# Chunk 6 of an attention and FP4 feed-forward block: gate and up in the maxima banks, its quantisation on VectorE, the half-sum copied by ScalarE

## The diff under test

Gate and up of chunk 6 are made in the four last key tiles of step 30, in the `mx` banks, and ScalarE only takes the tanh. GpSimd has no more part in chunk 6's products and second quantisation; VectorE does all four tiles, in two halves. ScalarE makes the copy of the first half's sum, in the first key tile of the second half. The turn of `attn` and the output product of the first half come one and two key tiles earlier.

```diff
@@ misc: the ring's places for gate and up
-                if here in places:
+                if here in places and c < LAST:
...
@@ order of the mx banks
-        for key in ([("N", STEPS - 1, 0), ...
+        for key in ([("G", LAST - 1, t) for t in range(QT)] + [("N", STEPS - 1, 0), ...
@@ tensor
-            def gate_up(t):
+            def gate_up(f, t):
...
+                    if i == STEPS - 2 and kt >= QT:
+                        gate_up(LAST - 1, kt - QT)
...
+                    if h == 1 and kt == 2:
+                        half_a_turn(0)
                     if h == 1 and kt == 3:
-                        half_a_turn(0)
-                    if h == 1 and kt == 5:
                         half_out(0)
@@ scalar
+            def tanh_of(f, t):
+                act.wait_ge(s_mxf, MN[("G", f, t)] + 1)
...
+                nc.scalar.activation(th[:, t, :], mxbank(("G", f, t))[:, 0:FF], ACT.Tanh, scale=0.5).then_inc(e_th, 1)
...
+                        if i == STEPS - 2 and kt > QT and idx == 1:
+                            tanh_of(LAST - 1, kt - QT - 1)
...
                     if h == 0 and kt == 0:
+                        tanh_of(LAST - 1, QT - 1)
                         o_out(STEPS - 2)
+                    if h == 1 and kt == 0:
+                        act.wait_ge(s_pv, 8 * STEPS)
+                        act.wait_ge(s_full, RN[("N", STEPS - 2)] + 1)
+                        put(osb[:, 0:HQ], o_ps[:, 0:HQ]).then_inc(e_osb, 1)
@@ gpsimd
                     normed(NG * c + 1)
+                    if c == LAST:
+                        normed(NG * c + 2)
+                        continue
@@ vector
-            def gated(f, t, n):
...
-            def gated_last(t):
+            def gated(f, t):
+                n = QT * (f - LAST + 1) + t + 1
+                dve.wait_ge(e_th, n)
+                dve.wait_ge(s_mxf, MN[("G", f, t)] + 1)
...
-            gated(LAST - 1, 2, 1)
-            h_power(0, s_hq0, QT * (LAST - 1) + 1, QT * (LAST - 1) + 1)
+            gated(LAST - 1, 0)
+            gated(LAST - 1, 1)
+            h_half(LAST - 1, 0, 1)
+            gated(LAST - 1, 2)
+            gated(LAST - 1, 3)
             n_recip(STEPS - 2)
-            h_power(1, s_hq0, QT * (LAST - 1) + 2, QT * (LAST - 1) + 2)
-            gated(LAST - 1, 3, 2)
-            h_half(LAST - 1, 1, 1)
+            h_half(LAST - 1, 1, 2)
...
-            def o_first():
-                dve.wait_ge(s_pv, 8 * STEPS)
-                dve.wait_ge(s_full, RN[("N", STEPS - 2)] + 1)
-                v.tensor_copy(osb[:, 0:HQ], o_ps[:, 0:HQ]).then_inc(e_osb, 1)
...
-            gated_last(0)
             half_mod(1)
             half_quant(1)
-            gated_last(1)
-            h_half(LAST, 0, 2)
+            gated(LAST, 0)
+            gated(LAST, 1)
+            h_half(LAST, 0, 3)
```

More of the change, by code:

```diff
@@ L206, in adaln_block @@
         s_res, s_out = sem("result"), sem("out_written")
-        e_h2, e_xq0, e_xq1, e_xq2, e_xq, e_tg, e_hh, e_hq0, e_hmg, e_hq1, e_hq2, e_hq = (
-            sem("tail_" + n) for n in ("h2", "xn", "up", "round", "xq", "gate_half", "h", "h_xn", "h_magic", "h_up", "h_round", "h_q"))
+        e_h2, e_xq0, e_xq1, e_xq2, e_xq, e_tg, e_hq0, e_hmg, e_hq1, e_hq2, e_hq = (
+            sem("tail_" + n) for n in ("h2", "xn", "up", "round", "xq", "gate_half", "h_xn", "h_magic", "h_up", "h_round", "h_q"))
         e_an, e_ah, e_xb, e_osb, e_rden, e_osb1, e_th = (
@@ L277, in adaln_block @@
             RN[key] = len(RN)
-        for key in ([("N", STEPS - 1, 0), ("T1", LAST, 0), ("O", LAST, 0), ("N", STEPS - 1, 1), ("O", LAST, 1)]
+        for key in ([("G", LAST - 1, t) for t in range(QT)] + [("N", STEPS - 1, 0), ("T1", LAST, 0), ("O", LAST, 0), ("N", STEPS - 1, 1), ("O", LAST, 1)]
                     + [("G", LAST, t) for t in range(QT)] + [("down", LAST, h) for h in range(2)]):
@@ L619, in widen @@
                 times(ps[:, 0:FF], xqT[:, t * P:(t + 1) * P], w[:, :]).then_inc(s_full, 1)
-            def gate_up(t):
-                ps = mxfree(("G", LAST, t))
-                pe.wait_ge(s_emp, RN[("T2", LAST, t // 2)] + 1)
+            def gate_up(f, t):
+                ps = mxfree(("G", f, t))
+                pe.wait_ge(s_emp, RN[("T2", LAST, t // 2) if f == LAST else ("T2", f)] + 1)
                 for n, w in enumerate((wgT, wuT)):
@@ L633, in h_turn @@
                 else:
-                    pe.wait_ge(s_hq, QT * f + 2)
-                    pe.wait_ge(e_hq, 1)
+                    pe.wait_ge(e_hq, 2)
                 cols = FR if m == FT - 1 else P
@@ L723, in _ @@
             x_turn(("T2", LAST, 0), e_xq, 1, range(2))
-            gate_up(0)
-            gate_up(1)
+            gate_up(LAST, 0)
+            gate_up(LAST, 1)
             for m in range(FT):
@@ L729, in _ @@
             down(LAST - 1)
-            gate_up(2)
-            gate_up(3)
+            gate_up(LAST, 2)
+            gate_up(LAST, 3)
             for h in range(2):
-                pe.wait_ge(e_hq, h + 2)
+                pe.wait_ge(e_hq, h + 3)
                 for n in range(2):
@@ L891, in _, with x_out @@
             act.wait_ge(s_qw, 64)
+            def x_out(h):
+                put(xqT[:, h * HQ:(h + 1) * HQ], full(("T2", LAST, h))[:, h * HQ:(h + 1) * HQ]).then_inc(s_emp, 1)
+            def tanh_of(f, t):
+                act.wait_ge(s_mxf, MN[("G", f, t)] + 1)
+                if t == 0:
+                    act.wait_ge(s_hq, QT * (LAST - 1))
+                    if f == LAST:
+                        act.wait_ge(e_hq, 2)
+                nc.scalar.activation(th[:, t, :], mxbank(("G", f, t))[:, 0:FF], ACT.Tanh, scale=0.5).then_inc(e_th, 1)
             for i in range(STEPS - 1):
@@ L918, in _ @@
             put(attnT[:, HQ:CH], full(("T1", LAST, 1))[:, 0:HQ]).then_inc(s_emp, 1)
[L920 to L929, removed]
             x_out(0)
-            tanh_of(0)
-            tanh_of(1)
+            tanh_of(LAST, 0)
+            tanh_of(LAST, 1)
             for m in range(FT):
@@ L937, in _ @@
             y_out(LAST - 1)
-            tanh_of(2)
-            tanh_of(3)
+            tanh_of(LAST, 2)
+            tanh_of(LAST, 3)
             for h in range(2):
@@ L1141, in _ @@
                         h_scaled(t, 2 * f + 1)
-                    if f < LAST - 1:
-                        gated(f, 2, QT * f + 3)
+                    gated(f, 2, QT * f + 3)
                     h_step(0, QT * f + 1)
                     h_rounded(0, QT * f + 1, QT * f + 1, RN[("hT", f - 1, FT - 1)] + 1 if f > 0 else 0)
-                    if f < LAST - 1:
-                        gated(f, 3, QT * f + 4)
+                    gated(f, 3, QT * f + 4)
                     normed(NG * c + 2)
@@ L1150, in _ @@
                     h_rounded(1, QT * f + 2, QT * f + 2, 0)
-                    for t in (2, 3) if f < LAST - 1 else ():
+                    for t in (2, 3):
                         h_scaled(t, 2 * f + 2)
-                    for t in (2, 3) if f < LAST - 1 else ():
+                    for t in (2, 3):
                         h_step(t, QT * f + t + 1)
@@ L1356, in h_half @@
                                 hsc[:, bl].unsqueeze(2).to_broadcast([P, 2 * FB, 16]), ALU.mult).then_inc(e_hq, 1)
-            def gated(f, t, n):
-                dve.wait_ge(s_emp, RN[("gate", f, t)] + 1)
-                v.scalar_tensor_tensor(out=tg[:, t, :], in0=th[:, t, :], scalar=1.0, in1=gc[:, t, :], op0=ALU.add, op1=ALU.mult).then_inc(e_tg, 1)
-                dve.wait_ge(e_tg, n)
-                dve.wait_ge(s_emp, RN[("up", f, t)] + 1)
-                v.tensor_tensor(hh[:, quarter(t)], tg[:, t, :], uc[:, t, :], ALU.mult).then_inc(e_hh, 1)
-                h_max(t, e_hh, n)
-            def gated_last(t):
[L1369 to L1373, removed]
+            def gated(f, t):
+                n = QT * (f - LAST + 1) + t + 1
+                dve.wait_ge(e_th, n)
+                dve.wait_ge(s_mxf, MN[("G", f, t)] + 1)
+                if f < LAST and t == 0:
+                    dve.wait_ge(s_hq, QT * f)
+                ps = mxbank(("G", f, t))
+                v.scalar_tensor_tensor(out=tg[:, t, :], in0=th[:, t, :], scalar=1.0, in1=ps[:, 0:FF], op0=ALU.add, op1=ALU.mult).then_inc(e_tg, 1)
+                dve.wait_ge(e_tg, n)
                 v.scalar_tensor_tensor(out=hh[:, quarter(t)], in0=tg[:, t, :], scalar=0.5, in1=ps[:, 512:512 + FF], op0=ALU.mult, op1=ALU.mult)\
                     .then_inc(s_mxe, 1)
-                h_max(t, s_mxe, MN[("G", LAST, t)] + 1)
+                h_max(t, s_mxe, MN[("G", f, t)] + 1)
             def side(i, kt, at):
@@ L1426, in side @@
                         a_power(slice(0, QT * P), s_xq0, c, c)
+                if 1 <= c < LAST:
                     places = ((2, 5, 0), (2, 7, 0), (3, 2, 0), (3, 4, 1))
@@ L1523, in half_quant @@
                                 asc[:, blks].unsqueeze(2).to_broadcast([P, 2 * XB, 16]), ALU.mult).then_inc(e_xq, 1)
-            o_first()
             half_norm(0)
@@ L1534, in _ @@
```

(12 more changed lines are left out.)

## The program it belongs to

```python
sa, ca, ga, sb, cb, gb = split(silu(c) @ wmod)          # (ga, gb kept at least 0.25 in size)
h = layernorm(x) * (1 + ca) + sa
q, k, v = heads(h @ Wq.T), heads(h @ Wk.T + bk), heads(h @ Wv.T)
a = merge(softmax(q @ k.T * scale) @ v)
x = x + ga * (a @ Wo.T + bo)
h = layernorm(x) * (1 + cb) + sb
gate, up = fp4(h) @ fp4(w_gate).T, fp4(h) @ fp4(w_up).T  # 128 -> 352
x = x + gb * (fp4(silu(gate) * up) @ fp4(w_down).T)      # 352 -> 128
```

## The kernel as it stood

| | before |
|---|---|
| time, median of 3 | 912.82 us (912.15 to 913.28) |
| the profiled execution's own time | 911.97 us |
| its span in the profile | 910.2 us |
| TensorE (PE) busy | 834.5 us, 92% |
| VectorE (DVE) busy | 752.9 us, 83% |
| ScalarE (ACT) busy | 661.4 us, 73% |
| GpSimd (POOL) busy | 378.1 us, 42% |
| chain that ended last | PE 72%, DVE 18%, ACT 6% |

### Profiler output for the unedited kernel

One profiled execution on the slowest core, in us unless ns is written; L12 is line 12 of the kernel. 1 busy time (PEld: TensorE's weight loads), 2 busy tenths in 40 slices (PEclk: granted clock), 3 DMA queues, 4 the chain that ended last, 5 costly groups with the idle time before them and its releaser, 6 DMA issues.

```text
span 910.2 us, 14140 instructions
## 1 busy us (share of the span) xinstructions
PE 834.5 (92%) x5050; PEld 337.7 (37%) x5050; DVE 752.9 (83%) x1010; ACT 661.4 (73%) x1311; POOL 378.1 (42%) x386
## 2 busy tenths in 40 slices
PE   5599899999999999999999999999999999999865
PEld 3243333333333433334333433334333433343334
DVE  6497997888898789897898789897898789885566
ACT  6017677878877787887887787877877787778731
POOL 2001152144574438534664448334653358163400
PEclk9559999999999999999999999999999999999986
DMA  3900300041113000122113000221110000000000
GB/s 119 283 13 2 117 25 13 24 129 48 36 48 105 25 24 25 51 80 47 48 48 105 14 24 26 74 56 36 48 48 13 14 24 25 2 1 25 1 1 23
DMA packets 33228, 42.53 MB, mean 47 GB/s; under 512 B 3908, under 2 KB 18696, under 8 KB 33160
## 3 DMA queue, kind: packets, MB, share of 16 engines
q1 hardware_dynamic: 33160, 41.65, 15.6%
HBM read 22.24 MB, written 18.87 MB: 45 GB/s over the span
## 4 chain that ended last, share of the span: by engine, by line
PE 72%; DVE 18%; ACT 6%; issue 2%; DMA 1%; SPq 0%; POOL 0%; DVEq 0%; ACTq 0%
PE ring L504 27%; PE o_ps L411 24%; DVE nm L1225 10%; PE ring L411 10%; PE ring L408 5%; ACT prob L898 4%; PE mx L467 4%; ACT osb L751 1%; PE mx L411 1%; DMA kparts<-prob 1%; PE ring L528 1%; DVE hsc L1325 1%; DVE hmax L1320 1%; DVE hinv L1328 0%; DMA kop<-kparts 0%
## 5 line engine op out<-in xcount | busy, mean ns | idle before, releaser
L1225 DVE TENSOR_REDUCE nm<-mx 128x1 f32<-128x1024 f32 x512 | 613.6, 1216 | 113.3 <-PE mx L467 108.0
L898 ACT ACTIVATE prob<-ring 128x512 f32<-128x512 f32 x992 | 529.6, 602 | 114.4 <-PE ring L504 110.0
L467 PE MATMUL mx<-kop,qop 62*128 62x512 f32 x1024 | 396.7, 466 | 17.7 <-DMA kop<-kparts 8.6
L504 PE MATMUL ring<-qop,kop 64*128 64x512 f32 x992 | 374.2, 452 | 14.6 <-ACT prob L898 12.3
L411 PE MATMUL o_ps<-prob,vst 128*9 128x512 f32 (+1 forms) x2112 | 271.0, 585 | 15.3 <-ACT osb L751 10.1
L504 PEld LDWEIGHTS ring<-qop,kop 64*128 64x128 f32 x992 | 163.2, 185 | 278.4 <-ACT prob L898 234.0
L467 PEld LDWEIGHTS mx<-kop,qop 62*128 62x128 f32 x1024 | 170.6, 191 | 52.4 <-DVE nm L1225 36.4
L411 PEld LDWEIGHTS o_ps<-prob,vst 128*9 128x9 f32 x2112 | 32.2, 88 | 91.5 <-ACT prob L898 48.5
L1063 POOL TENSOR_TENSOR attn<-nsb,rden 128x128 f32<-128x128 f32 x31 | 12.7, 409 | 109.4 <-DVE rden L1240 109.4
L1076 POOL TENSOR_SCALAR tg<-gc 128x352 f32<-128x352 f32 x26 | 36.3, 1397 | 23.8 <-DVE gc L1333 23.8
L751 ACT ACTIVATE shift<-ring 32x128 f32<-32x128 f32 x32 | 8.6, 268 | 41.4 <-PE ring L408 41.0
(11 more groups left out here) (181 smaller groups left out, 781.2 us busy)
## 6 DMA issues: line engine op xcount, KB each, us to landing
qop<-qparts SPq DMA_DIRECT2D x64, 128.0 KB, 3.8
kop<-kparts SPq DMA_DIRECT2D x32, 256.0 KB, 3.9
kparts<-parts SPq DMA_DIRECT2D x14, 512.0 KB, 3.7
qparts<-parts SPq DMA_DIRECT2D x14, 512.0 KB, 4.7
xin<-in_L_attn_x SPq DMA_DIRECT2D x8, 256.0 KB, 3.4
qop<-shift SPq DMA_DIRECT2D x128, 4.0 KB
xres<-in_L_attn_x SPq DMA_DIRECT2D x8, 256.0 KB, 2.8
out<-res SPq DMA_DIRECT2D x7, 256.0 KB, 2.5
```

The source lines that it names most:

```text
L467: last = nc.tensor.matmul(mxbank(("mx", u))[:, half * 512:(half + 1) * 512], qop[rows, 2 * g + v, q * P:(q + 1) * P].bitcast(F32R), kop[ro ...
L504: nc.tensor.matmul(free(("st", i, kt, idx))[:, :], kop[at:at + SROWS, 2 * g + r // 2, kt * P:(kt + 1) * P].bitcast(F32R), qop[at:at + SROW ...
L898: nc.scalar.activation(prob[:, kt % 2, head(i, kt, idx), :], ps[:, :], ACT.Exp, scale=SCALE).then_inc(s_emp, 1)
L1225: v.tensor_reduce(nm[:, j % 2, col:col + 1], mxbank(("mx", u))[:, :], AX_X, ALU.max, negate=True).then_inc(s_mxe, 1)
```

## Timing with the edit

| | before | after |
|---|---|---|
| time, median of 4 | 912.76 us (912.15 to 913.28) | 903.85 us (903.28 to 904.17) |
| the profiled execution's own time | 911.97 us | 904.05 us |
| its span | 910.2 us | 902.3 us |

What follows compares the result with a forecast made beforehand. The prediction took TensorE and ScalarE to run nearly level until TensorE stops, with one serial chain behind. Its terms, -3.4 - 0.8 - 1.0 + 0.6 = -4.6 us against 912.8, gave 908.2 us, 8 times in 10 between 906.0 and 910.6.

Steps and rivals of the forecast that it cites:

- TensorE's stop before the last 256 queries: Between the last step's two halves: TensorE idles 3.85 us for VectorE's copy of `o_ps`; removing this gives back 3.4 us.
- The slow groups behind the stop: Weighted products after the stop, 1.04 us instead of 0.62: about 1.4 us gained, 0.6 given back to ScalarE's pace, 0.8 net.
- the wait at the next turn: At the earlier turn of `attn`: VectorE, doing both halves of chunk 6, ends near 855.5 us, so TensorE loses 0.6 us.
- Gate and up: Chunk 6's eight products leave the ring and their copies, two leaving the last step: 1 us gained from shorter ScalarE work.
- Everything behind is one serial chain and shifts along: The stretch behind the terms priced before it: claimed to move earlier as a whole, with no gain or loss of its own.
- The way to the other side: Strongest counter-case: VectorE's two halves of chunk 6 end 5 us later, TensorE stands at the earlier turn, slow groups return: 914 us.
- GpSimd's idling keeps VectorE undisturbed: During VectorE's quantisation of both halves of chunk 6: GpSimd, idle, does not disturb VectorE; no size of its own given.

## Review

### Why the prediction was right in direction and half the size

**The main cause, as forecast: TensorE's stop before the last 256 queries is gone.** In the kernel before, TensorE stood 3.85 us for VectorE's copy of the first half's weighted sum, which was queued behind VectorE's quantisation of chunk 6. With ScalarE making that copy, and nothing else changed, the kernel took 907.85 us against 913.03: 5.2 of the 8.9 us. The traces show 4.25 us of it, 3.49 of stop and 0.76 behind it; the profiled execution of the kernel before was faster than each of the ten runs that 913.03 is the median of. In the change two parts remove the same stop: with the copy put back on VectorE, in the kernel after, the stop was 0.76 us and the time 904.38 us. The forecast priced the stop at 3.4 us; the traces show 3.85 becoming 0.36, that is 3.5 us.

**The slow groups behind the stop and the wait at the next turn, mis-sized.** The forecast took 1.4 us for TensorE's groups at lower clock behind the stop, of which its rows show one group with 0.42 us; it gave 0.6 back to ScalarE's pace, and took off another 0.6 for an expected wait at the turn (transposition) of `attn`: 0.2 us gained. The second half of the last step (its last 256 queries) went from 10.25 to 8.87 us: 1.4 us. Of this 1.13 us are the slow groups: with the turn and the output product at their old places in the kernel after, the first two key tiles took 2.59 us against 3.72 before, and the rest 6.53 us in both, so that nothing was given back to ScalarE's pace. The other 0.25 us are the earlier places, which the forecast did not price. The 0.6 us of wait did not come either. VectorE was done with chunk 6 at 854.20 us, not at 855.5, since the second tanh came 1 us before the time that the forecast took for it, and it waited 1.12 us for TensorE. But the price was too high for the forecast's own time too: at 855.5 us VectorE would have been only 0.2 us later than it was at its next work, which it began at 855.32 us.

The windows' view shows the clock of this stretch, kernel before (columns: stretch and its length; PE, PEld, DVE, ACT and POOL busy; granted clock; DMA share and GB/s):

```profile
854.00:863.00 9.00, 5.15 (x47) 1.95 (x40) 4.76 (x9) 3.43 (x8) 0.00 (x0) 0.81 0.00 0
```

and the kernel after:

```profile
854.00:863.00 9.00, 8.42 (x88) 3.89 (x88) 3.94 (x14) 7.51 (x15) 0.72 (x1) 1.00 0.01 3
```

The granted clock was 0.81 on average over the stop and what follows it, and 1.00 without the stop. Of the two levels, 1.2 and 2.4 GHz, TensorE was at the lower one after 3.85 us of idling, and stayed at the upper one through an idling of 0.36 or 0.76 us. The Trainium skill ("TensorE: Matmul & The Clock Gate", section "Part 1: The HAM clock gate") says that a monitor halves the array's clock when it has been idle; the trace agrees, with 1.04 us against 0.62 us for one and the same group.

**Gate and up, about right.** The forecast gave 1.0 us to their move out of the ring, from shorter ScalarE work, with two of the eight products gone from the last step. The first half ended 1.24 us earlier in the trace, start-up difference taken out: 0.27 us by the first group of the last step, and 0.97 us in its first half. The figure is steady: from the first score product of step 30 to the last product of the first half it is 37.65 to 37.66 us in the four kernels without the move, and 36.38 to 36.41 us in the four with it. No run made the move alone, so whether the shorter ScalarE work is the reason was not tested. With ScalarE's copy and VectorE's new order, but gate and up where they were, the kernel took 905.54 us; the full change took 903.85 us, so the move, VectorE's whole quantisation and the earlier places are together worth about 1.7 us (905.50 to 905.86 against 903.28 to 904.17, from different sets of runs; 1.2 us by the ratios); the traces show it as 1.2 us before the copy and 0.6 us behind it.

**"Everything behind is one serial chain and shifts along", wrong.** This is the step that cost the most. The diff also reorders VectorE's work behind the second half: the normalisation and quantisation now come before the gated product of tile 0. The forecast read that stretch as unchanged. In it VectorE had stood 3.11 us for a tanh, with 5 us of work behind that needed no tanh, and from there it ran to its last quantisation without a pause. The order alone, on the kernel before, brought 910.53 us against 913.03, 2.5 us; undone in the kernel after, it cost 1.9 us (2.2 us in the trace), and the wait of 3.11 us returned. In the traces the tail, from the last weighted product to the last addition, takes 38.7 us in all kernels with the old order and 36.3 to 36.5 us in all with the new one.

Sum: the forecast was 3.4 + 0.2 + 1.0 + 0 = 4.6 us; the traces give 3.5 + 1.4 + 1.2 + 2.2 = 8.3 us, less 0.4 us by which the after trace started late. So the forecast misses 2.2 us in the tail, 1.2 us in the second half and 0.3 us elsewhere, which with the late start taken off is 3.3 of the 4.3 us; the other 1.0 us by which the medians differ more than the profiled executions is not located.

**The way to the other side** (VectorE 5 us late, the stop moved to the earlier turn of `attn`, the slow groups back) did not come, and it was tested only in part. With ScalarE's copy alone VectorE was as late as before, and TensorE stood 0.32 us at the turn, with no slow group, but the turn was at its old place. From that trace the earlier turn would have stood some 1.6 us, by estimate: its place would have been near 857.2 us, and VectorE released it at 858.85.

### What to carry to other kernels

Read the order of each engine's program around a change, not only the work that moves: an in-order engine that stands at one item holds all that is behind it, and a swap of two items in the diff can be worth as much as the part that gives the change its name. When one engine waits for another, look at what is queued ahead of the releasing instruction; to move that instruction, or to finish the queue earlier, gains nearly the whole wait, and doing both adds little. An item that a change puts ahead of such an instruction can bring a new wait: in the kernel after TensorE waits 0.70 us for another copy of ScalarE's, behind a tanh that the change put there, though no run tested that cause. A stop of TensorE costs more than its length, since what follows runs at the lower clock for a while: here 3.85 us of stop brought 1.1 and 2.0 us more in the products behind it (10.25 and 11.11 us with the stop in two executions, 9.12 us without it and with the same places).

### What the runs showed of the hardware

The price of the same stop varies between executions. The kernel with the new order alone is the kernel before up to that point, and its first product of the second half starts at the same 858.61 us, but its second half took 11.11 us against 10.25. Its window:

```profile
854.00:863.00 9.00, 5.16 (x42) 2.03 (x38) 4.76 (x9) 3.15 (x7) 0.00 (x0) 0.67 0.00 0
```

The granted clock was 0.67 against 0.81: TensorE came back to 2.4 GHz later. The third weighted group behind the stop still took 1.04 us there, and 0.62 us in the kernel before. This fits the wider spread of that kernel's times (909.61 to 912.34 us) against 905.50 to 905.86 us for the one with both edits, which has no such stop; that the clock makes the whole spread was not tested.

The lower clock is not only found behind a long stop. In the kernel after, from 863 to 869 us, TensorE was busy 2.79 of 6 us, with no single wait above 1.23 us; the granted clock was 0.74 there and 0.50 from 869 to 876 us, where a pair of matmul instructions of 352 columns took 1.38 us, against 0.76 us at 880.50 us. Here it cost nothing that the trace shows, since VectorE, on which all behind it hangs, had no pause from 870.98 us on. The windows of the kernel after:

```profile
863.00:869.00 6.00, 2.79 (x17) 1.64 (x18) 3.86 (x13) 0.89 (x3) 0.00 (x0) 0.74 0.00 0
869.00:876.00 7.00, 6.44 (x16) 3.96 (x16) 5.67 (x21) 1.33 (x4) 0.70 (x1) 0.50 0.00 0
```

One VectorE instruction lost 1.05 us to GpSimd. The timelines of POOL and DVE of the kernel after:

```profile
881.38 1.27 POOL L1008 TENSOR_TENSOR res<-y,x 128x512 f32<-128x512 f32 x1 [10.44 <-ACT y L752]
...
881.45 1.58 DVE L1355 TENSOR_SCALAR tg<-gc 128x704 f32<-128x704 f32 x1
...
891.25 0.53 DVE L1355 TENSOR_SCALAR tg<-gc 128x704 f32<-128x704 f32 x1
```

The same scaling of 704 columns takes 0.53 us alone, and 1.58 us when it starts 0.07 us after GpSimd's addition. It ended 0.38 us after that addition, so it did most of its work behind it. The Trainium skill ("SBUF — State Buffer", section "SBUF: two separate sides") says that the two engines share a pair of ports as an exclusive lock; this row agrees. In the kernel before, the same addition fell on another VectorE instruction, which took 1.84 us against 0.89, so this loss is in both kernels and no part of the difference.

The change did remove such a loss elsewhere. The timelines of POOL and DVE of the kernel before, in the quantisation ahead of the late copy:

```profile
851.47 0.94 POOL L1083 TENSOR_TENSOR th<-uc,tg 128x352 f32<-128x352 f32 x1
...
851.93 1.23 DVE L1340 TENSOR_TENSOR th<-hh,hinv 128x704 f32<-128x704 f32 x1
```

Beside GpSimd's share of chunk 6, VectorE's half took 7.11 us (850.41 to 857.52), with this instruction at 1.23 us against 0.89 alone; in the kernel after, with GpSimd idle, the half that ends at 853.60 us took 5.59 us. So about 1.5 us of the copy's lateness came from GpSimd, and the forecast's "GpSimd's idling keeps VectorE undisturbed" was right.
